# Softmax maxima of a graph-attention layer: masked maximum passes replaced by ranks, powers of two and a sorted table

## The edit

The sources are ranked by score once, in the first four blocks. For each of 25 x 4 columns of 128 scores, one pass over all 3200 scores compares and sums: heads 0 and 1 on ScalarE (sign of the difference, summed), heads 2 and 3 on VectorE (is less, summed). Twice the rank is the source's place among 6400. GpSimd scatters the scores by place into a table in DRAM, 100 indirect transfers of 128 elements each; the table is read back, a running maximum fills it, and it is stored again. For TensorE, `power` holds for each source a bfloat16 power of two, by the place within one of 26 spans of 250 places, made as bits. Per block ScalarE makes a mask of signs from the strip as it is, and TensorE sums the powers of the block's edges with 25 matmuls into a 128x104 sum. VectorE reads the exponents (shift, convert, compare, add, reduce), which give the highest place; GpSimd fetches the score at that place, 100 indirect transfers. The blocks' weighing begins a group late, one block a turn; the last group catches up. `gone`, the four maxima of each block and their copy are gone.

```diff
 
+PLACES = 2 * NP
+SPAN = 250
+SPANS = -(-PLACES // SPAN)
+BATCHES = [(0, 10), (10, 15), (15, 20), (20, 25)]
...
-        far = ph.sb("far", [P, 1])
+        mask = ph.sb("mask", [P, U, T, P], BF16)
+        power = ph.sb("power", [P, T, HEADS, SPANS], mybir.dt.int16)
+        away = ph.sb("away", [P, 10 * HEADS, SPANS])
+        spans = ph.sb("spans", [P, HEADS, SPANS])
+        less, minus = ph.sb("less", [P, HEADS, T]), ph.sb("minus", [P, HEADS, T])
+        place, place_i = ph.sb("place", [P, T, HEADS]), ph.sb("place_i", [P, T, HEADS], I32)
+        bits_i = ph.sb("bits_i", [P, HEADS, SPANS], I32)
...
+        table = a_row[0:HEADS, :, :].rearrange("p h n -> p (h n)")
+        BY_SIGN = (0, 1)
+        BY_LESS = (2, 3)
+        CATCH_UP = {(0, 0): 15, (0, 2): 16, (1, 0): 17, (1, 2): 18, (2, 0): 19, (2, 2): 20, (3, 0): 21, (3, 2): 22, (4, 2): 23}
+        DECODE_AT = {(0, 2): 15, (1, 0): 16, (1, 2): 17, (2, 0): 18, (2, 2): 19, (3, 0): 20, (3, 2): 21, (4, 0): 22}
+        def ranks_at(k, i, heads):
+            if k >= len(BATCHES):
+                return []
+            every = [(t, h) for t in range(*BATCHES[k]) for h in heads]
+            n = -(-len(every) // WPT)
+            return every[i * n:(i + 1) * n]
...
+                e.memset(lowest[:], -FAR).then_inc(lowest_made, 1)
+                e.wait_ge(lowest_made, 1)
+                for h in range(HEADS):
+                    e.dma_start(K.ordered[h].rearrange("(a b) o -> a (b o)", a=P), lowest[:]).then_inc(lowest_in, 16)
+                e.wait_ge(lowest_in, 16 * HEADS)
+                bound = e.to_reg(PLACES - 1)
+                for n, (first, end) in enumerate(BATCHES):
+                    e.wait_ge(placed, n + 1)
+                    for t in range(first, end):
+                        for h in range(HEADS):
+                            if t > 0:
+                                e.wait_ge(scattered[h], 16 * t)
+                            e.indirect_dma_start(K.ordered[h], bass.IndirectOffsetOnAxis(ap=place_i[:, t, h:h + 1], axis=0), K.a_src[:, h, t:t + 1], None,
+                                                 bounds_check=bound, oob_is_err=True).then_inc(scattered[h], 16)
+                for h in range(HEADS):
+                    e.wait_ge(scattered[h], 16 * T)
+                    e.dma_start(table[h:h + 1, 0:PLACES], K.ordered[h].rearrange("a o -> o a")).then_inc(table_in, 16)
+                e.wait_ge(scanned, 1)
+                for h in range(HEADS):
+                    e.dma_start(K.ordered[h].rearrange("a o -> o a"), table[h:h + 1, PLACES:2 * PLACES]).then_inc(table_out, 16)
+                e.wait_ge(table_out, 16 * HEADS)
+                for j in range(T):
+                    e.wait_ge(decoded, j + 2)
+                    for h in range(HEADS):
+                        e.indirect_dma_start(top[:, h, j:j + 1], None, K.ordered[h], bass.IndirectOffsetOnAxis(ap=found[:, j, h:h + 1], axis=0)).then_inc(fetched, 16)
...
+                def weigh(g, k):
+                    j = g * U + k
+                    e.wait_ge(mask_made, j + 1)
+                    e.wait_ge(power_made, len(BATCHES))
+                    e.wait_ge(decoded, j + 1)
+                    for t in range(T):
+                        ins = e.matmul(highest[:, 0:HEADS * SPANS], mask[:, k, t, :], power[:, t, :, :].rearrange("p h s -> p (h s)").bitcast(BF16), start=t == 0, stop=t == T - 1)
+                    ins.then_inc(weighed, 1)
...
+                            if isinstance(g, int) and g == G - 1:
+                                if (k, i) in CATCH_UP:
+                                    weigh(*divmod(CATCH_UP[k, i], U))
+                            elif i == 1 and late(j, U):
+                                weigh(g - 1, k)
...
+                weigh(G - 1, U - 1)
...
                 def mark(g, k):
                     j = g * U + k
-                    if late(j, 1):
-                        e.wait_ge(top_made, HEADS * j)
-                    e.wait_ge(copied, NB * (j + 1))
-                    e.activation(gone[:], cnt_sb[:, SLOT[k], :], ACT.Relu, bias=far[:], scale=-FAR).then_inc(gone_made, 1)
+                    e.wait_ge(stripped, 2 * WPT * (j + 1))
+                    if late(j, U - 1):
+                        e.wait_ge(weighed, j - U + 2)
+                    if isinstance(j, int) and j == U - 2:
+                        e.wait_ge(placed, len(BATCHES))
+                    e.activation(mask[:, k, :, :].rearrange("p t d -> p (t d)"), strip[:, SLOT[k], :, :].rearrange("p t d -> p (t d)"), ACT.Sign).then_inc(mask_made, 1)
...
-                            if i == 2 and late(j, 2):
-                                mark(*ago(g, k, 2))
+                            if i == 1 and late(j, 1):
+                                mark(*ago(g, k, 1))
+                            if isinstance(g, int) and g == 0:
+                                for t, h in ranks_at(k, i, BY_SIGN):
+                                    if t > 0 or h != BY_SIGN[0]:
+                                        e.wait_ge(compared, len(BY_SIGN) * t + BY_SIGN.index(h))
+                                    e.activation(mask[:, U - 1, :, :].rearrange("p t d -> p (t d)"), a_row[:, h, :], ACT.Sign, bias=minus[:, h, t:t + 1], accum_out=less[:, h, t:t + 1]).then_inc(compared, 1)
...
+                def places(n):
+                    first, end = BATCHES[n]
+                    e.wait_ge(compared, len(BY_SIGN) * end)
+                    m = end - first
+                    link(e.tensor_scalar(place[:, first:end, 0:2], less[:, 0:2, first:end].rearrange("p h t -> p t h"), -1.0, float(NP), ALU.mult, ALU.add))
+                    link(e.tensor_scalar(place[:, first:end, 2:4], less[:, 2:4, first:end].rearrange("p h t -> p t h"), 2.0, 1.0, ALU.mult, ALU.add))
+                    link.settle()
+                    e.tensor_copy(place_i[:, first:end, :], place[:, first:end, :]).then_inc(placed, 1)
+                    some = away[:, 0:m * HEADS, :]
+                    link(e.tensor_tensor(some, place[:, first:end, :].rearrange("p t (h a) -> p (t h) a", a=1).broadcast_to([P, m * HEADS, SPANS]),
+                                         spans[:, 0:1, :].broadcast_to([P, m * HEADS, SPANS]), ALU.subtract))
+                    link.settle()
+                    link(e.scalar_tensor_tensor(out=some, in0=some, scalar=float(SPAN), in1=some, op0=ALU.is_le, op1=ALU.mult))
+                    link.settle()
+                    e.tensor_scalar(power[:, first:end, :, :].rearrange("p t h s -> p (t h) s"), some, 0.0, 128.0, ALU.max, ALU.mult).then_inc(power_made, 1)
+                def decode(g, k):
                     j = g * U + k
-                    if h == 0:
-                        if isinstance(j, int) and j == 0:
-                            e.wait_ge(a_in, 16 * HEADS)
-                        e.wait_ge(gone_made, j + 1)
-                        e.sem_inc(passed, 1)
-                    if h >= 2 or late(j, 1):
-                        e.wait_ge(top_made, HEADS * j + h - 1)
-                        e.sem_inc(passed, 1)
-                    e.tensor_tensor_reduce(junk[:, h % 2, :], a_row[:, h, :], gone[:], 1.0, -FAR, ALU.subtract, ALU.max,
-                                           top_j[:, k, h:h + 1]).then_inc(top_made, 1)
-                    if h == HEADS - 1:
-                        e.wait_ge(top_made, HEADS * (j + 1))
-                        e.tensor_copy(top[:, :, bass.ds(j, 1)].rearrange("p h a -> p (h a)"), top_j[:, k, :]).then_inc(top_put, 1)
+                    e.wait_ge(weighed, j + 2)
+                    e.tensor_scalar(bits_i[:].rearrange("p h s -> p (h s)"), highest[:, 0:HEADS * SPANS].bitcast(I32), 23, None, ALU.arith_shift_right).then_inc(worked, 1)
+                    e.wait_ge(worked, 4 * j + 1)
+                    e.sem_inc(passed, 1)
+                    e.tensor_copy(bits[:], bits_i[:]).then_inc(worked, 1)
+                    e.wait_ge(worked, 4 * j + 2)
+                    e.sem_inc(passed, 1)
+                    e.scalar_tensor_tensor(out=based[:], in0=bits[:], scalar=0.0, in1=spans[:], op0=ALU.is_gt, op1=ALU.mult).then_inc(worked, 1)
+                    e.wait_ge(worked, 4 * j + 3)
+                    e.sem_inc(passed, 1)
+                    e.tensor_tensor(bits[:], bits[:], based[:], ALU.add).then_inc(worked, 1)
+                    e.wait_ge(worked, 4 * j + 4)
+                    e.sem_inc(passed, 1)
+                    e.tensor_reduce(found[:, bass.ds(j, 1), :].rearrange("p a h -> p (a h)"), bits[:], AX, ALU.max).then_inc(decoded, 1)
...
-                            if late(j, 3):
-                                maximum(*ago(g, k, 3), i)
+                            if isinstance(g, int) and g == 0:
+                                for t, h in ranks_at(k, i, BY_LESS):
+                                    link.settle()
```

(93 more changed lines are left out.)

## The program it belongs to

```python
s_src = z @ a_src
s_dst = z @ a_dst
e = jax.nn.leaky_relu(s_src[edge_src] + s_dst[edge_dst], SLOPE)
m = jax.ops.segment_max(e, edge_dst, num_segments=N)
m = jnp.where(jnp.isfinite(m), m, 0.0)
ex = jnp.exp(e - m[edge_dst])
```

## Where the time went without the edit

| | us |
|---|---|
| median of 3 runs (lowest, highest) | 3979.9 (3979.58, 3987.86) |
| profiled execution, its own time | 3982.68 |
| its span | 3980.9 |
| VectorE busy over the span | 2075.6 (52%) |
| TensorE busy over the span | 2940.1 (74%) |
| GpSimd busy over the span | 925.1 (23%) |

### Its profile

One profiled execution on the slowest core, in us unless ns is written; L12 is line 12 of the kernel. 1 busy time (PEld: TensorE's weight loads), 2 busy tenths in 40 slices (PEclk: granted clock), 3 DMA queues, 4 the chain that ended last, 5 costly groups with the idle time before them and its releaser, 6 DMA issues. The chain is left out here.

```text
span 3980.9 us, 61040 instructions
## 1 busy us (share of the span) xinstructions
PE 2940.1 (74%) x15652; PEld 2353.9 (59%) x15653; DVE 2075.6 (52%) x4349; ACT 1085.5 (27%) x2483; POOL 925.1 (23%) x704
## 2 busy tenths in 40 slices
PE   3366666535777766994699789996886995797895
PEld 2133333324666646992355689995785883596784
DVE  5799999984655555446533521114266223435322
ACT  1033344432333211331232223332431222242221
POOL 0000000007776640330000023331000662000463
PEclk9798777766888776998899799998886997897998
DMA  2432333334443326652555466662963773685676
GB/s 76 166 112 93 110 132 132 132 116 124 105 104 90 88 71 228 185 151 74 208 174 163 183 180 182 184 175 83 327 229 126 188 190 100 218 289 190 160 189 192
DMA packets 358348, 619.12 MB, mean 156 GB/s; under 512 B 68052, under 2 KB 287640, under 8 KB 340600
## 3 DMA queue, kind: packets, MB, share of 16 engines
q1 hardware_dynamic: 268184, 521.04, 38.9%
q0 software_dynamic: 73216, 88.13, 11.9%
q10 hardware_dynamic: 16800, 8.20, 0.9%
HBM read 452.64 MB, written 167.39 MB: 156 GB/s over the span
## 5 line engine op out<-in xcount | busy, mean ns | idle before, releaser
L2400 ACT ACTIVATE blk_hidT<-blk_h,blk_w 128x128 f32<-128x128 f32 x1152 | 328.4, 368 | 865.0 <-PE blk_h L2358 865.0
L2358 PE MATMUL blk_h<-blk_xT,blk_w 128*128 128x128 f32 x4608 | 555.7, 278 | 0.0
L2358 PEld LDWEIGHTS blk_h<-blk_xT,blk_w 128*128 128x128 f32 x4608 | 538.2, 194 | 0.9
L2368 PE MATMUL blk_y<-ffn_w,blk_hidT 128*128 x2304 | 530.2, 380 | 0.0
L2322 POOL DMA_INDIRECT blk_xg<-xn,gidx x200 | 196.0, 980 | 1364.5 <-POOLq L68 1187.5
L771 PE MATMUL cnt_acc<-cnt_hot_cell,cnt_hot_src 125*128 x1216 | 302.1, 407 | 249.5 <-DVE cnt_hot_cell L878 248.3
L2433 DVE TENSOR_TENSOR blk_y<-blk_y,ffn_b 128x256 f32<-128x256 f32 x200 | 84.9, 425 | 718.7 <-PE blk_y L2368 711.1
L2368 PEld LDWEIGHTS blk_y<-ffn_w,blk_hidT 128*128 128x128 f32 x2304 | 423.5, 191 | 49.1 <-issue 0.7
L2333 POOL DMA_INDIRECT xres<-blk_y,sidx x200 | 316.9, 1585 | 581.9 <-DVE blk_y L2436 397.9
L1485 POOL DMA_INDIRECT att_got<-feat,att_index x272 | 389.3, 1431 | 158.2 <-issue 84.0
L771 PEld LDWEIGHTS cnt_acc<-cnt_hot_cell,cnt_hot_src 125*128 x1216 | 136.0, 112 | 409.1 <-issue 366.5
(11 more groups left out here) (399 smaller groups left out, 3855.0 us busy)
## 6 DMA issues: line engine op xcount, KB each, us to landing
blk_w<-in_L_w1b SPq DMA_DIRECT2D x88, 1028.0 KB
blk_w<-in_L_w1b SPq DMA_DIRECT2D x112, 514.0 KB
agg_block<-adj SPq DMA_DIRECT2D x50, 832.0 KB
adj<-cnt_strip SPq DMA_DIRECT2D x25, 1600.0 KB, 7.1
adjT<-cnt_counts SPq DMA_DIRECT2D x25, 1600.0 KB, 10.5
agg_block<-adj SPq DMA_DIRECT2D x50, 768.0 KB
agg_block<-adjT SPq DMA_DIRECT2D x25, 832.0 KB, 4.4
agg_feat<-feat SPq DMA_DIRECT2D x150, 128.0 KB, 4.3
```

The costliest lines, as they stand in the source:

```text
L2358: ins = e.matmul(h_ps[s][c // 4][:, (c % 4) * 128:(c % 4 + 1) * 128], w1[:, s4, h * F + c * 128:h * F + (c + 1) * 128], xT[:, s, h, :], st ...
L2368: ins = e.matmul(y_ps[s][:, 0:D], hidT[:, s, c, :], w2[:, bass.ds(x_, 1), c, :].rearrange("p a f -> p (a f)"), start=c == 0, stop=c == FC - 1)
L2400: e.activation(hidT[:, s, c, :], h_ps[s][c // 4][:, (c % 4) * 128:(c % 4 + 1) * 128], func, bias=w1[:, s4, H * F + c:H * F + c + 1]).then_ ...
```

## Measured

The kernel now needs 2.2% more time.

The changed kernel took 4070.9 us (median) against 3981.1 before: ratio 1.0217, interval 1.0197 to 1.0237. It is slower by about 90 us, where 71 us faster was forecast. Of its four executions one took 13331 us, is counted as slow and stands outside the ratio; the other three took 4065.1 to 4071.5 us.

A forecast was written before the change was run, and what follows sets the result against it. The prediction took VectorE to bound the edge-counting phase: 360 us of its work removed less 237 added gives 123, of which 52 are lost where TensorE bounds late blocks; 71 remain, 3909 us, range 3820 to 3970.

The forecast's parts named there:

- VectorE bounds the phase: Edge-counting phase, about 150 to 893 us: VectorE busy 90.28 us from 600 to 700 us, TensorE 62.34.
- the masks cost 2.36 us for each unit of 500 edges: One-hot masks on VectorE in the counting phase: 254.7 + 104.4 us for 152 units, 2.36 us each.
- Rank passes with a sum run at the rate of the maxima, 180 us: First four blocks: VectorE's 50 rank passes of 3200 elements at 3.6 us each add 180 us.
- The rival: Rank passes run at two elements a cycle despite their sum: 80 us more go, 3829 us; no separate chance given.
- ScalarE carries the other 50 passes beside it: First four blocks: ScalarE does 50 rank passes beside VectorE's 50; no time added for them.
- VectorE sheds 123 us: Counting phase: about 360 us of VectorE work removed, 237 added for rank passes, decodes, places and scan.
- 52 us of this are lost, since TensorE bounds the late blocks at 16 to 17 us: 21 blocks after the fourth: weighing adds 3 to 4 us to TensorE's 15; 2.5 x 21 = 52 us lost.
- One floor for all late blocks: The 21 blocks after the fourth: TensorE bounds them at 16 to 17 us, VectorE averaging 14 us without maxima.
- The strongest way to slower: GpSimd's 100 scatters and 100 fetches hold VectorE at scan and end, TensorE some 24 us a block: about 4010 us; slower 0.08.

## Afterwards

### Why the prediction was wrong

The main cause of the measured outcome is two-fold, and both parts are measured. The rank passes put 187 us into the first four blocks of the counting phase, in front of the edge masks (with all 100 passes left out these blocks fell from 352.7 to 165.5 us and the kernel from 4070.9 to 3892.7). The late blocks, 4 to 24, freed of the maxima, give back only 87 us (558.6 to 471.9) and the tail behind them 29, which does not pay for it. The largest single reason that a run shows is a wait: at nearly every decode VectorE stood until TensorE had weighed (85.7 us in all), and began the next masks only behind it (with only the decodes of groups 1 to 3 moved two windows on, the late blocks fell from 471.9 to 417.6 us and the kernel from 4070.9 to 4017.6).

Point by point:

- *VectorE bounds the phase, and the masks cost 2.36 us for each unit of 500 edges:* right for the kernel before, which is busy there 689 of 758 us. After the change no engine is busy for more than 68% of the late blocks.
- *Rank passes with a sum run at the rate of the maxima, 180 us:* right; 3545 ns each against 3484 for a maximum. The rival, that they run at twice that rate and save 80 us more (half of 180 would be 90), is out. The Trainium skill, "VectorE: DVE Perf Modes", section "The perf-mode tier table", gives `tensor_scalar` on fp32 in SBUF two elements a cycle (1227 ns for 2048), an estimate of 1.9 us for 3200; the trace does not bear this out for the form with a sum, an operation of its own in the profile (TENSOR_SCALAR_CACHE_REDUCE). A form without a sum did come out that way in the same kernel: the last operation that makes the powers of two, also from fp32 to a two-byte type, took 430 ns for 520 elements and 702 ns for 1040, 0.52 ns for each further element, where the form with a sum took 1.1.
- *ScalarE carries the other 50 passes beside it:* right, but they were no free help. Without VectorE's 50 passes, 175 us of its work, the first four blocks fell by 78 us only, since VectorE then stood 88.0 us there for ScalarE's results.
- *VectorE sheds 123 us:* nearly right; over the phase its busy time fell by 108 (688.9 to 581.0), with a scan of 13.5 us that had been put at about half.
- *52 us of this are lost, since TensorE bounds the late blocks at 16 to 17 us:* this is the step that failed. At 16.5 us the 21 late blocks would have taken 347 us; they took 472. VectorE's idle time grew by 150 us there, not 52, and by 197 over the phase (69 to 265), with 38 in the first four blocks and 8 in the tail; 108 us less work and 197 more idle make the 89 by which the phase grew. The forecast counted TensorE's weighing as load, at 3 to 4 us a block (it measured 1.4), and overlooked that the decode is a wait in VectorE's queue, put before the masks of the window that TensorE needs next. Eleven blocks of the middle took 20.5 us each; with the decode moved, 16.0; with no weighing, decodes and fetches at all, 15.0. In the middle the place of this one wait was thus worth 4.5 us a block, all of the weighing, decodes and fetches 1.0 more. That 16.0 lies near the forecast's 16 to 17 is luck: TensorE was busy for 12.8 of it, and did not bound the block by its load.
- *One floor for all late blocks:* that was wrong as well. With the decode moved the 21 blocks still took 417.6 us, 71 above the 347. The eleven middle blocks lie 5 us below the forecast, blocks 4 to 7 63 us above it and the last six 13. Blocks 4 to 6 have twice the mask matmuls of the late ones (64 against 32, block 7 has 56), and block 6 holds the scan, where VectorE stood 9.0 us and worked 13.5 in that run; the mean hid both. In the last six the catching up goes on, and with weighing, decodes and fetches left out they fell from 111.9 to 81.5 us.
- *The strongest way to slower, GpSimd's scatters and fetches holding VectorE and the end:* the direction was right and the cause was not. VectorE waited 4.1 us at the scan and 7.3 us for the last fetch. Where VectorE came to the scan sooner, it waited there longer (19.5 us with all rank passes left out). A middle block took 20.5 us, not some 24.

What stays open: which wait sets the floor of 15 us a middle block with no weighing, decodes and fetches, where TensorE is busy 78% and ScalarE and VectorE about 65%. In those eleven blocks TensorE waited 18.7 us for ScalarE's copies into the strip and 1.7 for VectorE's masks, which points to these copies, but no run changed them. Whether the rank passes could be hidden, say by spreading them over more blocks, was not tried.

### What to carry to other kernels

Work taken from the bounding engine shortens a stage only down to its next chain, so look at each queue for what the new work waits for, not only for what it costs: a consumer on an engine that works through its queue in order, as VectorE did here, belongs some windows behind its producer, with the work that feeds the producer ahead of it. A one-time set-up in front of a pipeline is paid in full where the pipeline has to wait for it (here 187 us); weigh it against what the remaining blocks can give back at their floor, which a run with the new work left out shows at once (here 17 us in all).

### What the runs showed of the hardware

- The running maximum over 6400 elements on 4 partitions took 13.5 us, 2.1 ns an element, where a maximum or a sum over 3200 took 1.1 ns an element.
- Five dependent operations on 128x104, 0.21 to 0.27 us each, took 2.0 us from the start of the first to the end of the last, 0.4 us from the start of one to the start of the next.
- The form with a sum ran at about half the rate of one without: a compare with a sum over 3200 fp32 elements took 1.1 ns an element, while a maximum and a multiplication without one, also of one fp32 source and a two-byte result, took 0.52 ns for each element beyond 520.
- A gap on TensorE was paid for twice. After 5.02 us without masks eight matmuls took 2.83 us at a granted clock of 0.50, the lower of the two levels (1.2 GHz), where the eight before the gap took 1.51 us at 1.00, and the granted clock over eleven blocks was 0.86 with the gaps and 0.97 without. The Trainium skill, "TensorE: Matmul & The Clock Gate", section "Part 1: The HAM clock gate", says that the throttled clock is the default and activity releases it; the trace agrees, with these numbers.
